# Transposed target one-hots made by ScalarE instead of VectorE in a four-layer graph network kernel

### Which function is being tuned?

```python
h = (x @ W).reshape(n, HEADS, OUT_DIM)
a_src = jnp.einsum('nhc,hc->nh', h, att_src)
a_dst = jnp.einsum('nhc,hc->nh', h, att_dst)
e = jax.nn.leaky_relu(a_src[src] + a_dst[dst], 0.2)
m = jax.ops.segment_max(e, dst, num_segments=n)
e = jnp.exp(e - m[dst])
denom = jax.ops.segment_sum(e, dst, num_segments=n)
alpha = e / (denom[dst] + 1e-16)
out = jax.ops.segment_sum(h[src] * alpha[:, :, None], dst, num_segments=n)
```

### What does the change do?

DVE's comparison goes. ACT writes |partition index - target| into `onehot_T` and then relu(1 - that) over it in place. ACT does this ahead of its other work for the next group, after the scaling (first pass) or the source scores (second pass) of the turn before. The semaphore "turned", which TensorE and the load of the next targets wait for, is now raised by ACT.

```diff
+                def target_onehots(g, reused):
+
+                    act.wait_ge(*ph.at("dloc_in", 16 * (g + 1)))
+                    if reused:
+                        act.wait_ge(*ph.at("ad_mm", 2 * g))
+                    nc.scalar.activation(onehot_T, dloc_T, ACT.Abs, bias=iota_col[:, 0:1], scale=-1.0).then_inc(ph("far"), 1)
+                    act.wait_ge(*ph.at("far", g + 1))
+                    nc.scalar.activation(onehot_T, onehot_T, ACT.Relu, bias=ones[:, 0:1], scale=-1.0).then_inc(ph("turned"), 1)
+
...
                 act.wait_ge(*scores)
+                target_onehots(0, False)
                 if heads > 1:
...
                     after = 2 if it is not TURNS else LEFT - 1 - b
+                    if after > 0:
+                        target_onehots(g + 1, True)
                     if heads > 1 and after > 0:
                         block_onehots(ROUND * g + ROUND, (2 * b + 2) % RING, not first_group)
...
                     nc.vector.tensor_tensor_scan(both[0:n, ::-1], reset_T[0:n, P:0:-1], banks[4][0:n, P - 1::-1], LOW,
                                                  ALU.add, ALU.max).then_inc(ph("scan"), 1)
-                    dve.wait_ge(*ph.at("dloc_in", 16 * (g + 1)))
-                    if reused:
-                        dve.wait_ge(*ph.at("ad_mm", 2 * g))
-                    nc.vector.tensor_scalar(onehot_T, dloc_T, iota_col[:, 0:1], None, ALU.is_equal).then_inc(ph("turned"), 1)
```

More of the change, by code:

```diff
@@ L334, in gnn_four_layers @@
         eight |= {k: STEPS for k in ("mm", "added")}
-        eight |= {k: ROUNDS for k in ("as_tr", "linked", "joined", "back", "turned", "small", "old", "rho", "rho_mm", "rescale",
+        eight |= {k: ROUNDS for k in ("as_tr", "far", "linked", "joined", "back", "turned", "small", "old", "rho", "rho_mm", "rescale",
                                       "own_col", "ad_sum")}
```

### What did one profiled run look like?

The page is one execution under the profiler, slowest core; times in us unless marked ns, Lnnn a source line. Parts: engine busy times, 40 slices in busy tenths (PEclk is TensorE's granted clock), DMA queues, the critical chain, the costliest instruction groups (busy, mean ns, idle before and its releaser), DMA issues. The chain is left out here.

```text
span 3509.9 us, 58726 instructions
## 1 busy us (share of the span) xinstructions
PE 2575.1 (73%) x11066; PEld 1797.0 (51%) x11067; DVE 2363.3 (67%) x6714; ACT 1251.8 (36%) x2780; POOL 2170.6 (62%) x2205
## 2 busy tenths in 40 slices
PE   4779999955766663788888788888889636666661
PEld 3456666633444441466665555666666424444440
DVE  8766666535666667566667335777774438888888
ACT  2122222223333333666666233333333533333331
POOL 0077777727777773577777305777772367777772
PEclk9789999986777776899999899999999867777775
DMA  3155555534444450788888403333332044444441
GB/s 88 44 153 173 172 172 169 161 92 121 126 125 125 127 122 12 229 266 264 261 260 257 88 21 93 104 104 102 102 103 39 22 119 127 127 126 127 127 84 37
DMA packets 235551, 453.74 MB, mean 129 GB/s; under 512 B 49949, under 2 KB 149685, under 8 KB 235446
## 3 DMA queue, kind: packets, MB, share of 16 engines
q0 software_dynamic: 99840, 274.68, 29.7%
q1 hardware_dynamic: 135606, 178.02, 15.1%
HBM read 380.24 MB, written 72.28 MB: 129 GB/s over the span
## 5 line engine op out<-in xcount | busy, mean ns | idle before, releaser
L1533 DVE TENSOR_TENSOR acc<-acc,psum 128x256 f32 (+2 forms) x2080 | 876.1, 421 | 399.6 <-PE psum L1064 243.8
L1064 PE MATMUL psum<-G,onehot 128*128 128x256 f32 x2496 | 781.8, 409 | 158.2 <-DVE acc L1533 139.7
L1064 PEld LDWEIGHTS psum<-G,onehot 128*128 128x128 f32 x2496 | 429.2, 192 | 398.6 <-DVE acc L1533 281.9
L654 POOL DMA_INDIRECT G<-table_gcn,srcI x416 | 394.7, 949 | 304.2 <-DVEq L1489 174.6
L654 POOL DMA_INDIRECT G<-table_msg,srcI x416 | 396.0, 952 | 207.9 <-issue 90.5
L654 POOL DMA_INDIRECT G<-table_gate,srcI x416 | 405.8, 975 | 159.8 <-issue 84.5
L1218 PE MATMUL psum<-G,onehot 128*128 128x258 f32 (+1 forms) x576 | 224.6, 543 | 4.2 <-DVE G L1723 1.5
L1096 PE MATMUL psum<-w_gate,HT 128*128 128x256 f32 x832 | 218.8, 386 | 0.0
L1879 DVE SCALAR_TENSOR_TENSOR G<-H,G 128x256 f32<-128x256 f32 x416 | 175.5, 422 | 55.7 <-DMA G<-table_gate,srcI 35.5
L654 POOL DMA_INDIRECT G<-table_heads,srcI x144 | 148.6, 1032 | 92.4 <-DMA table_heads<-H 48.8
L1314 PE MATMUL psum<-Q,H 128*128 x832 | 200.6, 385 | 3.2 <-DVE G L1942 3.2
(11 more groups left out here) (292 smaller groups left out, 4992.9 us busy)
## 6 DMA issues: line engine op xcount, KB each, us to landing
H<-gate_rows SPq DMA_DIRECT2D x416, 128.0 KB
gate_rows<-HT SPq DMA_DIRECT2D x52, 512.0 KB
HT<-dloc_rows SPq DMA_DIRECT2D x52, 512.0 KB, 4.3
gate_rows<-Q SPq DMA_DIRECT2D x46, 512.0 KB
HT<-in_edge_attr SPq DMA_DIRECT2D x52, 128.0 KB
G<-table_gcn,srcI POOLq DMA_INDIRECT x416
G<-table_gate,srcI POOLq DMA_INDIRECT x416
G<-table_msg,srcI POOLq DMA_INDIRECT x416
```

The costliest lines, as they stand in the source:

```text
L654: pool.indirect_dma_start(out=places[b][:, k, 0:width], out_offset=None, in_=table, in_offset=bass.IndirectOffsetOnAxis(ap=srcI[:, step:st ...
L1064: nc.tensor.matmul(banks[4 + k % 2][:, 0:D], onehot[:, k, :], G[:, k, 0:D], start=True, stop=True).then_inc(ph("mm"), 1)
L1533: nc.vector.tensor_tensor(acc[:, bass.ds(reg, 1), 0:width], acc[:, bass.ds(reg, 1), 0:width], banks[sums_in[k % len(sums_in)]][:, 0:width] ...
```

### How long did it take before?

| what | value |
|---|---|
| median of 3 executions | 3510.5 us (3508.52 to 3514.1) |
| profiled execution, time | 3511.7 us |
| profiled execution, span | 3509.9 us |
| busy: PE / DVE / ACT / POOL | 2575.1 / 2363.3 / 1251.8 / 2170.6 us |
| POOL gather instruction from table_gcn, x416, mean | 949 ns |
| ACT, 128x512 f32 (L829) and 128x1024 f32 (L942), mean | 630 and 1057 ns |
| DVE comparison L1648, 128x2048 bf16, x52 | 715 / 722 / 949 ns (min / median / max) |

### What was expected?

POOL's back-to-back gathers were taken to set the first pass's pace and limit the second's gain, with DVE nearly full there. Gains of 7 us (first pass) and 8 us (second) made 15 us less: 3495.5 us, range 3482 to 3509.

### Did it help?

Change in run time: -0.3%.

The changed kernel took 3497.96 us (median of 7, 3495.61 to 3500.19) against 3510.08 us before (median of 7, 3504.75 to 3514.1). The ratio is 0.997, with a 95% interval of 0.9959 to 0.998: 12.1 us, or 0.3%, faster. Its profiled execution took 3495.6 us with a span of 3493.8 us, 16.1 us under the span before.

The account below looks back on a forecast made before the run.

Parts of the forecast that it names:

- POOL sets the pace of the first pass, and the comparison holds POOL up: First pass: TensorE waits 4.25 us per group for POOL's gathers; a gather meeting DVE's comparison takes 1.29 us, not 0.95.
- 0.34 us per group: Both passes: time each group's gathers on POOL would save once DVE's comparison is gone; 26 x 0.34 is 9 us.
- The forecast for the first pass: First pass: 7 us gain kept out of 26 x 0.34, 9 us, since the one-hots come late.
- The one-hots would be ready 0.3 us late, and TensorE's slack would take that up: First pass: one-hots ready near 1091.8 against first use at 1091.52; TensorE's 4.25 us of slack covers the wait.
- as estimated (4.0): ACT's two 2048-wide one-hot operations: about 2.0 us each, 4.0 us together, scaled from narrower operations.
- the ring: First pass: scaling 6.9, one-hots 4.0, rest 10.1 us make groups 21.0, not 20.6; loses 10 us, 3520 us; slower 0.11.
- The second pass gains 8 us: Second pass: nearly full DVE gets 19 us back, but gathers give only 9 us; 8 us kept.
- The gathers limit the second pass's gain to 26 x 0.34 us: Second pass: gathers give only 9 us and can't be outrun by much, though DVE gets 19 us back.

### Why the prediction came out right, and which of its steps did not

The main cause of the measured outcome is that POOL is no longer held up in the first pass. Its gathers there take 15.7 us less from first to last (547.6 to 531.9 us), exactly what their own durations lost once DVE's 128x2048 comparison was gone (stretch of 28.5 to 12.8 us), and POOL waited for nobody in either kernel. The total was forecast as 3495.5 us and measured as 3498.0, within the range, but that it came so close is luck: two misses of opposite sign stand behind it.

**POOL sets the pace of the first pass, and the comparison holds POOL up: right.** In seven of the eight traces POOL waits for nothing there, and its gathers take 519 us plus their stretch. When a strided comparison of 1.8 us was put on DVE, with ACT still making the one-hots, gathers took up to 2.93 us and the first to last gather 47.3 us longer for 47.5 us of stretch; the whole pass took 48.5 us more. With the original comparison cut in four, DVE worked 0.6 us longer per group and the pass was not longer (657.9 us against 660.7); a shorter chain on DVE is thus not what paid. The Trainium skill, "SBUF — State Buffer", section "Who interferes with whom", says that a DVE comparison in its two-port modes and a GpSimd instruction can't both have the shared port pair, and that the later one is blocked until the first is done. The trace agrees that the two don't run side by side: the gather of 2.93 us ended 0.1 us after the strided comparison's end. It doesn't show the order, as that gather had begun 1.0 us ahead of the comparison, nor which mode the comparison ran in.

**0.34 us per group: mis-sized.** That was read from one gather that began 0.24 us behind the comparison's start. Fifteen gathers of the pass were of this kind. Ten others were already running when the comparison began; they took 1.84 to 1.95 us, some 1.0 longer than usual. Together the 25 lost 15.0 us, 0.60 each. The forecast for the first pass was 7 us; the profiled executions show 16.4.

**The one-hots would be ready 0.3 us late, and TensorE's slack would take that up: the slack held in the profiled execution, but isn't safe.** ACT took 1.99 and 2.00 us for its two operations, as estimated (4.0), and in the group shown the one-hots were 0.5 us early. TensorE waited 1.8 us in all. But the ring that was named as the strongest way to the other side (scaling, one-hots, products and maxima, exponents, scaling again) is there and close. In a run with the same first pass, in which only 30 more instructions lay ahead of the second, TensorE waited 11 times for the one-hots, 22.0 us, and the pass took 651.1 us instead of 644.3; with 60 more it took 648.5. With three short extra comparisons on DVE it took 660.1, at gathers that were not stretched more. In these three traces the ring isn't alone: DVE also stood idle for 3.8 to 4.1 us without a releaser at the head of the first pass's loop, in four turns (15.9 us), four (15.9 us) and six (23.5 us), against one (3.8 us) in the changed kernel's trace. Before the change DVE waited there for TensorE anyway, 3 to 4 us in most groups, so that idle time would not show; in these traces the wait is shorter. What the pass would take without this idle time, no run tests. How much of it the other executions of the changed kernel have is open: only one has a trace.

**The second pass gains 8 us: wrong, this is the step that failed.** It took 1.1 us more (684.4 to 685.5). The gain was there and was given back. Removing instructions from DVE moved its loop in the second pass, and since then DVE stands idle for 3.1 to 3.5 us at the loop's head in each of six turns, 19.9 us, while 30 more packets of code are brought in. With 30 filling instructions ahead of the loop, and nothing else changed, this idle time and the 30 packets were gone, the second pass took 666.0 us, and the kernel 3484.01 us (0.9922 of the one before, 0.9909 to 0.9936). The counter-test: the kernel before, with 190 filling instructions, got the idle time too and took 3525.46 us, 15.7 more than beside it. The Trainium skill, "Runtime: NRT & Kernel Launch", section "Instruction fetch mechanics", says that a jump back to code outside what an engine holds makes it wait for a fetch; both runs agree, by the idle time that went or came with the packets.

**The gathers limit the second pass's gain to 26 x 0.34 us: too low.** Without the idle time it gained 18.4 us. Its stretch fell from 42.6 to 25.9 us, by 16.7, and the gathers from 561.9 to 544.8. POOL waited for nobody in either: the gaps between its gathers sum to 126.4 us in both, so the gathers' own durations gave 17.1 of the 18.4 us. Only 7.9 us of the stretch before lay on gathers that overlapped the comparison; why others, beside DVE's remaining operations, got shorter too is open. DVE, which had 26 x 0.72 = 19 us less to do, is close behind: with the six idle times POOL's gaps grew to 129.4 us.

So 9 us more than forecast came from the first pass in the profiled execution, and 9 less from the second.

### What carries over to other kernels?

An engine that issues gathers back to back is a pace of its own: sum what its instructions take beyond their usual duration, and see which operations of the neighbour engine they overlap. After any edit of an engine's program, compare the counts of code packets on the two pages and look for idle time without a releaser at the heads of loops: here 30 instructions ahead of a loop doubled the gain, from 12.1 to 24.8 us. Such idle time can also lie beneath another wait, and comes to light when that wait goes. Work moved to a third engine should be checked for a ring through it, also where the first trace shows slack.

### What the hardware did that was not expected

- In the second pass a loop of 359 to 377 instructions on DVE ran without new code loads or with five packets of 8 KB per turn, by its place alone. The idle time was 2.8 to 3.5 us a turn, and 3.8 to 4.1 where it showed in the first pass. Blocks of 128 instructions, with no load for a loop within three of them, fit all eight programs; the size of a block was worked out from their places and not measured by itself.
- A comparison of 128x700 bf16 took 0.40 us in plain order and 1.8 us in strided order (the middle ones of 156 and 52), and the strided one held POOL for all of its time.
- Three comparisons of 0.40 us, each waiting for the one before, let a gather pass between them at its usual 0.95 us, and that pass's stretch was 7.0 us; four of 0.334 us without waits in place of one of 0.72 us took only 3.3 us of stretch away.
- Most of the stretch that was left in the first pass, 12.8 us, lay beside another DVE operation, the 128x512 f32 comparison that makes forward one-hots (L1643). In the changed kernel 59 gathers ran beside it and the addition to the accumulator, with 1.10 us as the middle duration and 1.45 as the longest; 80 ran beside the addition alone, and none took over 0.95.
